# Four of nine feed-forward accumulations moved from VectorE to ScalarE and GpSimd, with the early score units spread over more steps

### Which function is being tuned?

```
x = x + 0.5 * ffn(layernorm(x))
x = x + attention(layernorm(x))          # 16 heads of 8, causal, linear position bias
x = x + 0.5 * ffn(layernorm(x))

def ffn(xf):
    probs   = softmax(xf @ router_w)                     # 8 experts
    combine = probs where among the 2 largest, else 0
    routed  = sum_e combine[:, e] * (silu(xf @ w1[e]) @ w2[e])
    gate, up = split(xf @ shared_gate_up)
    shared  = sigmoid(xf @ shared_gate_w) * ((silu(gate) * up) @ shared_down)
    return routed + shared
```

### What does the change do?

In batch j = 3 the accumulations of steps 1, 3, 5 and 7 (`SIDE`) leave VectorE. ScalarE does `scale_side` for each: four activations of 128x128 that multiply the `Y_BANK` by `coef` (an operand with one value per partition) into an SBUF tile `side`. GpSimd adds the four products up (`add_side`, three times 128x512) and adds the sum to X (`finish_ffn3`). The semaphore `y_used` counts only the accumulations that VectorE still does (`y_count`). The second edit replaces the table of early units: one in step (2, 7), two in (2, 8), one in (3, 2) and two in every other step of j = 3; the last step has two in place of four.

```diff
-        EARLY_STEPS = {0: 2, 1: 2, 2: 2, 3: 2, 4: 2, 5: 2, 6: 2, 7: 2, 8: 4}
+        EARLY_STEPS = {(2, 7): 1, (2, 8): 2, (3, 0): 2, (3, 1): 2, (3, 2): 1, (3, 3): 2, (3, 4): 2, (3, 5): 2,
+                       (3, 6): 2, (3, 7): 2, (3, 8): 2}
+        SIDE = tuple(C * (B - 1) + n for n in (1, 3, 5, 7))
+        def y_count(i):
+            return i - sum(s < i for s in SIDE)
...
             # GpSimd
+            def add_side(k):
+                pool.wait_ge(side_scaled, k + 1)
+                if k >= 2:
+                    pool.wait_ge(side_added, k - 1)
+                nc.gpsimd.tensor_tensor(side[:, 0], side[:, 0], side[:, 1 + (k - 1) % 2], ALU.add).then_inc(side_added, 1)
+            def finish_ffn3():
+                pool.wait_ge(side_added, len(SIDE) - 1)
+                pool.wait_ge(y_used, y_count(C * B))
+                xt = X[:, (B - 1) * NT:B * NT, :]
+                nc.gpsimd.tensor_tensor(xt, xt, side[:, 0], ALU.add).then_inc(x_ffn3, 1)
...
                     if kind == 0 and b == B - 1:
                         low_qk(1, 0)
+                        add_side(1)
                         split_smax(0)
                         low_qk(1, 1)
+                        add_side(2)
...
                     if kind == 0 and b == B - 1:
+                        add_side(3)
                         split_smax(1)
+                        finish_ffn3()
...
             # ScalarE
                         if j != B or n > 1:
                             silu(C * j + n)
+                        if C * j + n - 1 in SIDE:
+                            scale_side(SIDE.index(C * j + n - 1))
...
+            def scale_side(k):
+                i = SIDE[k]
+                j, n = divmod(i, C)
+                ac.wait_ge(y_ready, i + 1)
+                if k == 0:
+                    ac.wait_ge(coef_ready, j + 1)
+                if k >= 3:
+                    ac.wait_ge(side_added, k - 2)
+                dst = side[:, 0 if k == 0 else 1 + (k - 1) % 2]
+                for t in range(NT):
+                    m = nc.scalar.activation(dst[:, t, :], Y_BANK[i % 3][:, t * P:(t + 1) * P], ACT.Copy,
+                                             scale=coef[:, j % 2, t, n:n + 1])
+                m.then_inc(side_scaled, 1)
...
             # VectorE
-                        accumulate(C * j + n)
+                        if C * j + n not in SIDE:
+                            accumulate(C * j + n)
...
-                        if j == B - 1:
-                            for G, i in early_scores(n):
-                                maxima(G, i)
+                        for G, i in early_scores(j, n):
+                            maxima(G, i)
...
             # TensorE
                 if i >= 3:
-                    pe.wait_ge(y_used, i - 2)
+                    if i - 3 in SIDE:
+                        pe.wait_ge(side_scaled, SIDE.index(i - 3) + 1)
+                    else:
+                        pe.wait_ge(y_used, y_count(i - 2))
...
                     if n == 0 and i == 0:
-                        pe.wait_ge(y_used, C * B)
+                        pe.wait_ge(y_used, y_count(C * B))
+                        pe.wait_ge(side_scaled, len(SIDE))
```

More of the change, by code:

```diff
@@ L65, in macaron_block @@
         act = sb("act", [P, 3, S])
-        gated = sb("gated", [P, S])
+        gated, side = sb("gated", [P, S]), sb("side", [P, 3, NT, D])
         qk_rest = sb("qk_rest", [P, 2, S])
@@ L104, in macaron_block @@
         y_ready, y_used = sem("y_ready"), sem("y_used")
+        side_scaled, side_added, x_ffn3 = sem("side_scaled"), sem("side_added"), sem("x_ffn3")
         qk_ready, qk_high, qk_sub = sem("qk_ready"), sem("qk_high"), sem("qk_sub")
@@ L139, in macaron_block, with early_scores @@
         EARLY = 2 * NU
-        EARLY_STEPS = {0: 2, 1: 2, 2: 2, 3: 2, 4: 2, 5: 2, 6: 2, 7: 2, 8: 4}
+        EARLY_STEPS = {(2, 7): 1, (2, 8): 2, (3, 0): 2, (3, 1): 2, (3, 2): 1, (3, 3): 2, (3, 4): 2, (3, 5): 2,
[3 more added lines that the diff above has]
+            return i - sum(s < i for s in SIDE)
         def score_bank(u):
             return banks[(2, 7)[u % 2]] if u < EARLY else banks[(2, 7, 0)[(u - EARLY) % 3]]
-        def early_scores(n):
-            first = sum(EARLY_STEPS[k] for k in EARLY_STEPS if k < n)
-            return [divmod(u, NU) for u in range(first, first + EARLY_STEPS.get(n, 0))]
+        def early_scores(j, n):
+            first = sum(EARLY_STEPS[k] for k in EARLY_STEPS if k < (j, n))
+            return [divmod(u, NU) for u in range(first, first + EARLY_STEPS.get((j, n), 0))]
         def score_units(g):
@@ L263, in _ @@
             for b in range(B):
-                sp.wait_ge(y_used, C * (B + b + 1))
+                sp.wait_ge(y_used, y_count(C * (B + b + 1)))
                 sp.dma_start(out[b].rearrange("(t p) d -> p t d", p=P), X[:, b * NT:(b + 1) * NT, :]).then_inc(stored, 16)
@@ L309, in route @@
                 if j >= 2:
-                    pool.wait_ge(y_used, C * (j - 1))
+                    pool.wait_ge(y_used, y_count(C * (j - 1)))
+                if j - 2 == B - 1:
+                    pool.wait_ge(side_scaled, len(SIDE))
                 nc.gpsimd.tensor_scalar(coef[:, j % 2, :, E], th[:, :], 1.0, 0.25, ALU.add, ALU.mult)
@@ L564, in moments @@
                 elif kind == 1:
-                    v.wait_ge(y_used, C * (b + 1))
+                    v.wait_ge(y_used, y_count(C * (b + 1)))
+                    if b == B - 1:
+                        v.wait_ge(x_ffn3, 1)
                 else:
@@ L629, in accumulate @@
                 if i >= 1:
-                    v.wait_ge(y_used, i)
+                    v.wait_ge(y_used, y_count(i))
                 for t in range(NT):
@@ L860, in ffn @@
                             part(*of)
-                        if j == B - 1:
-                            for G, k in early_scores(n):
-                                score_pair(G - 2, k)
+                        for G, k in early_scores(j, n):
+                            score_pair(G - 2, k)
                         if j == B:
```

### Where does the old version spend its time?

How to read it: one execution, slowest core, us unless ns; L and a number is a source line. 1 busy time by engine, 2 the same in 40 slices (tenths; PEclk the granted TensorE clock), 3 DMA queues, 4 the chain that set the end, 5 groups by cost and what they waited for, 6 DMA issues and landing times.

```text
span 317.2 us, 7138 instructions
## 1 busy us (share of the span) xinstructions
PE 285.7 (90%) x2328; PEld 185.2 (58%) x2328; DVE 251.5 (79%) x1049; ACT 171.6 (54%) x326; POOL 125.5 (40%) x255
## 2 busy tenths in 40 slices
PE   0898998989986998999799999999999999999994
PEld 0687886977652534334343344333444798889894
DVE  3659798788999678998788989999522697988775
ACT  2423432532442667977688888787888243334330
POOL 1385255406143225546414544565622352520200
PEclk9999999999997569999999999999999999999999
DMA  6910000650050014421104411110000001000011
GB/s 170 238 27 3 0 2 2 208 166 25 4 198 2 2 54 151 151 54 52 53 19 136 152 54 52 53 55 2 2 4 2 1 2 33 2 21 16 1 33 35
DMA packets 20669, 17.73 MB, mean 56 GB/s; under 512 B 2461, under 2 KB 19421, under 8 KB 20573
## 3 DMA queue, kind: packets, MB, share of 16 engines
q1 hardware_dynamic: 19912, 17.05, 18.0%
q10 hardware_dynamic: 720, 0.23, 0.3%
HBM read 9.74 MB, written 7.34 MB: 54 GB/s over the span
## 4 chain that ended last, share of the span: by engine, by line
PE 59%; DVE 18%; POOL 8%; issue 7%; ACT 4%; DMA 2%; SPq 1%; DVEq 0%; POOLq 0%; ACTq 0%
PE bank L834 14%; PE bank L964 10%; PE bank L932 9%; PE bank L772 7%; DVE X L632 6%; PE bank L774 5%; PE bank L773 5%; DVE masked_s L700 4%; POOL probs L367 3%; DVE stats L569 2%; PE bank L905 2%; DMA X<-in_x 2%; PE bank L974 2%; ACT probs L477 2%; PE bank L987 1%
## 5 line engine op out<-in xcount | busy, mean ns | idle before, releaser
L700 DVE CUSTOM_DVE_ANT_0 masked_s<-bank,causal_sb 128x512 f32<-128x512 f32 (+3 forms) x256 | 109.7, 485 | 12.9 <-PE bank L905 12.8
L477 ACT ACTIVATE probs<-bank 128x512 f32<-128x512 f32 x160 | 89.7, 602 | 27.7 <-PE bank L932 26.8
L632 DVE SCALAR_TENSOR_TENSOR X<-bank,coef,X 128x128 f32<-128x128 f32 x288 | 80.7, 342 | 20.9 <-PE bank L834 14.5
L834 PEld LDWEIGHTS bank<-w_sb,act 128*128 128x128 f32 x512 | 67.7, 193 | 5.6
L834 PE MATMUL bank<-w_sb,act 128*128 128x128 f32 x512 | 68.0, 276 | 0.0
L367 POOL TENSOR_SCALAR_AFFINE_SELECT probs<-probs 128x512 f32<-128x512 f32 x64 | 39.7, 635 | 67.9 <-ACT probs L477 67.9
L905 PE MATMUL bank<-KA,QA 54*128 54x512 bf16 (+3 forms) x256 | 59.2, 318 | 6.7 <-DVE smax L700 6.0
L416 ACT ACTIVATE act<-bank 128x512 f32<-128x512 f32 x72 | 41.8, 594 | 40.1 <-PE bank L774 40.1
L932 PE MATMUL bank<-QA,KA 57*128 57x128 bf16 (+3 forms) x256 | 58.9, 315 | 0.2
L964 PE MATMUL bank<-probs,VA 128*32 128x256 f32 (+2 forms) x640 | 52.6, 396 | 1.4 <-issue 0.9
L772 PE MATMUL bank<-XH,w_hi 128*128 128x512 f32 x88 | 42.8, 486 | 5.1 <-DVE gated L617 2.3
(11 more groups left out here) (77 smaller groups left out, 320.1 us busy)
## 6 DMA issues: line engine op xcount, KB each, us to landing
qk_scratch<-qk_parts SPq DMA_DIRECT2D x8, 384.0 KB, 2.6
QA<-qk_scratch SPq DMA_DIRECT2D x32, 96.0 KB, 2.3
KA<-qk_scratch SPq DMA_DIRECT2D x32, 96.0 KB, 2.3
qk_scratch<-qk_parts SPq DMA_DIRECT2D x8, 256.0 KB, 2.9
qk_scratch<-qk_parts SPq DMA_DIRECT2D x8, 128.0 KB, 2.8
QA<-smaxT SPq DMA_DIRECT2D x64, 3.0 KB
out_x<-X SPq DMA_DIRECT2D x4, 256.0 KB, 2.3
X<-in_x SPq DMA_DIRECT2D x3, 256.0 KB, 6.2
```

The costliest lines, as they stand in the source:

```text
L477: nc.scalar.activation(dst, src, ACT.Exp).then_inc(exp_done, 1)
L632: m = nc.vector.scalar_tensor_tensor(X[:, b * NT + t, :], Y_BANK[i % 3][:, t * P:(t + 1) * P], coef[:, j % 2, t, n:n + 1], X[:, b * NT + t ...
L700: r = nc.vector.tensor_tensor_reduce(masked_s[:, u % 4, off:off + n], bank[:, off:off + n], causal_sb[:, S - n:S], 1.0, -3e38, ALU.add, AL ...
L834: m = nc.tensor.matmul(Y_BANK[i % 3][:, r], a, w2_sb[:, n, :], start=True, stop=True)
```

### How long did it take before?

| what | value |
|---|---|
| median of 3 runs | 321.56 us (320.27 to 321.93) |
| the profiled execution | 318.92 us, of which the span from first to last instruction is 317.2 us |
| busy share of the span | PE 90%, DVE 79%, ACT 54%, POOL 40% |
| mean granted TensorE clock | 0.973 of 2.4 GHz |

### What was predicted before the run?

VectorE was taken to bound the last batch; 4.2 us of accumulations and 1.8 of units leave, some 4 us of waits return, and the maximum rows open attention 1.5 us earlier: 321.56 - 1.5, rounded 320.0 us, range 316.8 to 322.8.

### Faster or slower?

The kernel now needs 0.53% less time.

| what | before | changed |
|---|---|---|
| median of 20 runs each, us | 321.8 (319.6 to 325.31) | 320.64 (317.41 to 323.55) |
| the profiled execution, us | 318.92 (span 317.2) | 320.82 (span 319.1) |
| mean granted clock in it | 0.973 | 0.968 |

The ratio is 0.9947, with a 95% interval of 0.9922 to 0.9973: some 1.7 us less. It leaves disturbed runs out, so it isn't the quotient of the two medians.

The account below looks back on a forecast made before the run.

Parts of the forecast that it names:

- holes ahead of `rest_qk`: Batch j = 3: VectorE stands still 82.1 to 83.75 and 88.0 to 89.6, as `high_qk` waits behind scalings.
- hole ahead of accumulation (3, 2): Batch j = 3: VectorE, done with unit 6 at 79.0, waits until 79.7 for product (3, 2).
- What bounds the opening: Start of attention: maximum rows, there at 98.9, come last, behind accumulation (3, 8) at 98.05; first value matmul 1.6 us earlier.
- The price of a scaling: ScalarE: four 128x128 activations take 1.1 us, interpolated 0.9 plus a fifth; the skill's page gave 1.27, upper bound 2.2.
- 3.7 us from the end of the copy: End of j = 3: time from the end of `copy_smax` until the maximum rows have landed by DMA.
- the distance to the first value matmul: Start of attention: first value matmul follows the first score matmul by 2.04 us as before, at 101.0.
- behind them nothing is tied to absolute time, so I carry a shift there to the end of the kernel undiminished: After attention's first matmuls: their shift, 1.5 us, reaches the kernel's end in full.
- The forecast clock: TensorE's granted clock at attention's start: still falls to 0.50 for some 17 us, from about 98.
- The clock does not fall: Rival, 2 in 10: TensorE stays at 2.4 GHz as attention opens, up to 3.4 us on top: 316.7 to 318.5.
- The waits eat it all: Rival, 2 in 10: products half a microsecond later in each scaling step, rows at 100.4, no gain: 321.6, within 0.7.
- Slower, through ScalarE: Rival, 15 in 100: each scaling microsecond counts three times ahead of the maximum rows; slower over 1.63 us, 323.2 at 2.2.
- the accumulation at 85.66: VectorE: takes 1.12 without GpSimd work, as at 77.25 beside it, so nothing charged for sharing memory.

Follow-up runs that it names:

- e1: Kernel before with only the four accumulations moved, the table of early units left old: 321.23 us, ratio to before 0.9979.
- e2: Kernel before with only the new table of early units, all accumulations on VectorE: 320.65 us, ratio to before 0.9998.
- e3: Changed kernel with the maximum rows' transposes a step earlier, their copy ahead of the last scaling, their DMAs ahead of other writes: 319.99 us, 0.9956.
- e4: Changed kernel with each scaling made a second time, into a tile nobody reads: 325.41 us, ratio to before 1.0144.
- e9: Kernel before with new early-unit table, maximum rows sooner, units of steps (3, 3) and (3, 5) ahead of `rest_qk`, all accumulations on VectorE: 319.99 us, 0.9937.
- e6: Kernel before with thirteen extra unread matmuls in TensorE's slack at the end of batch j = 3: 320.3 us, ratio to before 0.9952.
- e5: Changed kernel with twelve extra unread matmuls of 512 columns where TensorE waits: 318.47 us, ratio to before 0.9871.
- e7: Changed kernel with maximum rows sooner and VectorE's units of steps (3, 3) and (3, 5) ahead of `rest_qk`: 317.39 us, ratio to before 0.9864.
- e8: Changed kernel with maximum rows sooner, units of steps (3, 3) and (3, 5) ahead of `rest_qk`, and extra unread matmuls on TensorE: 316.77 us, 0.986.

### Why was the prediction right?

Forecast were 1.5 us; 1.7 were measured, with an interval of 0.9 to 2.5 us by the ratio. The prediction's instants are carried over by adding 0.57, by which this execution is late ahead of the change:

| step | predicted, with 0.57 added | measured |
|---|---|---|
| four scalings | 1.1 long | 1.14, next instruction after 1.01 |
| holes ahead of `rest_qk` | 1.65 and 1.6 | 1.76 and 1.67 |
| hole ahead of accumulation (3, 2) | 0.7 | 0.57 |
| scaling of step 3 / 5 / 7 starts | 82.57 / 88.42 / 94.02 | 83.07 / 89.05 / 94.88 |
| `copy_smax` ends | 95.77 | 96.46 |
| last reading of unit 19 | 100.02 | 100.50 |
| first score matmul | 99.47 | 100.53 |
| first value matmul | 101.57 | 102.02 |

**What bounds the opening.** As forecast: VectorE is relieved, the scalings give most of it back in holes, and the first score matmul is released by the DMA of the rows.

**The price of a scaling.** 1.1 was taken, the interpolated 0.9 and a fifth on top; 1.14 was measured, with the next instruction 1.01 after the start. The Trainium skill (ScalarE: Activation LUTs, section "What ACT_TABLE_LOAD costs") gave 1.27 by the prediction's estimate. The trace lies between the interpolation and that, close to what was taken; the fifth on top was a guess that came out well.

**Terms that were mis-sized.** The steps that carry a scaling come 0.5 to 0.9 later than laid out. Of the 1.06 us by which the first score matmul was missed, 0.69 had come about by the end of the copy, and 0.37 is the term "3.7 us from the end of the copy", which measured 4.07 (96.46 to 100.53). Against that stood the distance to the first value matmul: carried over as 2.04, measured 1.49: unit 19 was read at 100.50, ahead of the late first score matmul, and so nothing between the two matmuls waited for it. The errors cancel in part: the first score matmul moved by 0.57 in place of 1.63, the first value matmul by 1.12 in place of 1.57. That the end came to 1.7, close to the 1.5, is partly luck, since a term that the sum put at nothing, the next one, made up for what was missing.

**The step that failed: "behind them nothing is tied to absolute time, so I carry a shift there to the end of the kernel undiminished".** Between the first value matmul and the seventh copy the gain grows by 0.55. The forecast clock, 0.50 for some 17 us, was wrong: it fell at about 100.6 and stayed low for 13.65 us, against 17.07 before. Every run with a stretch of 13.65 and no further one up to the seventh copy has that copy 47.85 to 47.89 behind the first value matmul (the changed kernel, e1, e2), and every run with 17.07 has it 48.44 to 48.65 behind (before, e3, e4, e9). So the 0.55 go with the 3.41 us less at 1.2 GHz. No run changes that stretch alone; e6, which loses all 17.07 us of it, has the copy 45.09 behind, 3.35 less than before, and by that 3.41 us would be worth 0.67 (an estimate).

**The rivals.** "The clock does not fall" didn't come true, but e5 and e6 confirm its price at the sixth and seventh copy: 3.2 and 3.4 us where "up to 3.4" was said; in the times less is seen. "The waits eat it all" was half right. The three scalings started 0.50, 0.63 and 0.86 later than laid out, where it asked for half a microsecond more in each step, and the first score matmul moved by 0.57 only. The waits eat the accumulations' share of the opening (e2), not that of the early units. "Slower, through ScalarE" has its slope confirmed by e4; it needed a dearer scaling.

**A reading that was off.** The prediction took the accumulation at 85.66 as one without GpSimd work beside it. In the trace of before GpSimd's `low_qk` runs from 85.11 to 86.27, into that accumulation. The one at 82.65, where GpSimd stands idle, takes 1.12 as well, so the conclusion holds.

**What stays open.** Why the executions of one kernel are at 1.2 GHz for different lengths of time deep in attention, and with it why e6's gain at the seventh copy reaches its median only by half, and why e2 opens attention as early as the changed kernel and has no gain in its ratio.

### What carries over to other kernels?

Work that is moved to an idle engine stands in that engine's order: what follows it there, and who waits for that, costs as much as the work that was saved, until the relieved engine is given something to do in the hole (here two units ahead of one subtraction: 2 us). Try each half of a change by itself before crediting it: here one half gave the whole of the opening (1.17 us), the other more than half of it (0.62), and both together no more (1.12). Read gains as distances inside one execution from a point ahead of the change when the clock makes whole executions differ by more than the gain.

### What was not expected of the hardware?

- The clock stayed at 1.2 GHz while TensorE was nearly full: 11.76 busy of 12 us at 0.50 in the changed kernel from 102 to 114, and as much before from 101 to 113. It did so for 10.24 us (e7), 13.65 (changed) or 17.07 (before) in all. The Trainium skill (TensorE: Matmul & The Clock Gate, section "What's actually happening") says that sustained work raises it again; here that agrees only in the end, after these times.
- It also fell for 3.41 us in windows where TensorE was busy 7.34 and 7.33 of 8 us (at 200 and 216 in the changed kernel), and stayed at 2.4 GHz in the same windows of before, where TensorE was busy 7.25 and 7.34.
- With e5's fills in TensorE's slack it stayed at 2.4 GHz through the whole opening; with the same fills in e8 it fell once, for 3.41 us from 107.0.
- GpSimd adds two 128x512 SBUF operands in 1.27 to 1.29 us, where an operation of the same shape in the layer norm takes 1.04.
